# Four sums over partitions and a row's spread, made on four column groups of TensorE in place of the whole array

### What is the reference?

```python
deg = jnp.sum(A, axis=0) + jnp.sum(A, axis=1) - jnp.diagonal(A)
d_inv_sqrt = jnp.where(deg > 0, jax.lax.rsqrt(deg), 0.0)
L_norm = d_inv_sqrt[:, None] * (jnp.diag(deg) - A) * d_inv_sqrt[None, :]
_, U = jnp.linalg.eigh(L_norm)
agg = jnp.einsum('mn,bnd->bmd', U.T, features)
h = jax.nn.relu(agg @ W1 + b1)
out = jnp.einsum('nm,bmd->bnd', U, h @ W2 + b2)
```

### Which lines change?

The four sums and the spread are each made by four products in place of one. Each has 128x32 weights (32 columns of ones, or a unit column broadcast 32 wide), the same moving data, and writes 32 partitions of the same bank. The signal is raised by the last of the four. The matrix-vector product is as it was.

```diff
             def unit(k):
-                return ident[:, (k + 1) % P:(k + 1) % P + 1].to_broadcast([P, P])
+                return ident[:, (k + 1) % P:(k + 1) % P + 1].to_broadcast([P, 32])
+
+            def everywhere(into, weights, column):
+
+                for q in range(4):
+                    m = pe.matmul(into[32 * q:32 * q + 32, :], weights, column, start=True, stop=True)
+                return m
...
-                pe.matmul(bank[0][:, 0:2], ones[:, 0:P], xn[:, 0:2], start=True, stop=True).then_inc(norm_ps, 1)
+                everywhere(bank[0][:, 0:2], ones[:, 0:32], xn[:, 0:2]).then_inc(norm_ps, 1)
...
-                    pe.matmul(bank[2][:, 0:2 * j], unit(k), lapw[:, t0, N:N + 2 * j], start=True, stop=True).then_inc(rowz_ps, 1)
+                    everywhere(bank[2][:, 0:2 * j], unit(k), lapw[:, t0, N:N + 2 * j]).then_inc(rowz_ps, 1)
...
-                pe.matmul(bank[4][:, 0:1], ones[:, 0:P], xn[:, 2:3], start=True, stop=True).then_inc(tail_ps, 1)
+                everywhere(bank[4][:, 0:1], ones[:, 0:32], xn[:, 2:3]).then_inc(tail_ps, 1)
...
-                pe.matmul(bank[3][:, 0:1], ones[:, 0:P], xp[:, 0:1], start=True, stop=True).then_inc(vy_ps, 1)
+                everywhere(bank[3][:, 0:1], ones[:, 0:32], xp[:, 0:1]).then_inc(vy_ps, 1)
...
-                pe.matmul(bank[2][:, 4 * NB:4 * NB + 1], ones[:, 0:P], xp[:, 1:2], start=True, stop=True).then_inc(vp_ps, 1)
+                everywhere(bank[2][:, 4 * NB:4 * NB + 1], ones[:, 0:32], xp[:, 1:2]).then_inc(vp_ps, 1)
...
-            pe.matmul(bank[2][:, 0:2 * j], unit(STEPS), lapw[:, NT - 1, N:N + 2 * j], start=True, stop=True).then_inc(rowz_ps, 1)
+            everywhere(bank[2][:, 0:2 * j], unit(STEPS), lapw[:, NT - 1, N:N + 2 * j]).then_inc(rowz_ps, 1)
```

### What does the profiler show before the change?

One profiled execution on the slowest core, in us unless ns is written; L12 is line 12 of the kernel. 1 busy time (PEld: TensorE's weight loads), 2 busy tenths in 40 slices (PEclk: granted clock), 3 DMA queues, 4 the chain that ended last, 5 costly groups with the idle time before them and its releaser, 6 DMA issues.

```text
span 5218.5 us, 76031 instructions
## 1 busy us (share of the span) xinstructions
PE 3302.7 (63%) x18918; PEld 2330.4 (45%) x18918; DVE 4171.1 (80%) x26705; ACT 1070.2 (21%) x4761; POOL 362.2 (7%) x1807
## 2 busy tenths in 40 slices
PE   6888888878887777777776764656722232234148
PEld 4556665666666666666663221222212232223124
DVE  7666666777777888888888999999977888988956
ACT  1111111222222222222221123433301200200001
POOL 1111111111111111100000000000000000000000
PEclk5555555555555555555557777878955555656669
DMA  2000000000000000000000000000000000000001
GB/s 65 1 1 1 1 1 1 2 1 1 2 1 1 1 1 1 1 1 1 1 1 1 1 1 1 1 1 1 1 1 1 0 0 0 0 0 0 0 0 33
DMA packets 20810, 17.51 MB, mean 3 GB/s; under 512 B 6544, under 2 KB 16784, under 8 KB 20368
## 3 DMA queue, kind: packets, MB, share of 16 engines
q1 hardware_dynamic: 20368, 12.65, 0.9%
HBM read 8.41 MB, written 4.20 MB: 2 GB/s over the span
## 4 chain that ended last, share of the span: by engine, by line
DVE 61%; PE 30%; issue 6%; ACT 1%; SPq 0%; DMA 0%; POOL 0%; DVEq 0%
PE bank L591 10%; PE bank L603 6%; PE bank L595 3%; PE bank L574 3%; DVE qp L1384 2%; DVE ycol L1017 2%; DVE dif L1746 2%; PE bank L586 2%; DVE tau_row L1033 2%; DVE ts L1049 2%; DVE qp L1371 2%; DVE jcol L1041 2%; DVE gated L1031 1%; DVE lapw L1052 1%; DVE pcol L1029 1%
## 5 line engine op out<-in xcount | busy, mean ns | idle before, releaser
L591 PE MATMUL bank<-lapw,hid 128*32 128x160 f32 (+3 forms) x10200 | 660.4, 421 | 59.1 <-DVE lapw L990 16.2
L662 PE MATMUL bank<-hid,rows 128*128 128x512 f32 (+1 forms) x504 | 318.2, 797 | 275.8 <-ACT dif L397 273.6
L591 PEld LDWEIGHTS bank<-lapw,hid 128*32 128x32 f32 x10200 | 394.7, 162 | 184.2 <-DVE lapw L1052 82.2
L603 PE MATMUL bank<-xp,ones 128*128 128x1 f32 x1020 | 298.9, 362 | 278.6 <-DVE xp L1041 278.6
L601 PE MATMUL bank<-xp,ones 128*128 128x1 f32 x1020 | 298.9, 362 | 185.4 <-DVE xp L1023 185.4
L603 PEld LDWEIGHTS bank<-xp,ones 128*128 128x128 f32 x1020 | 255.3, 311 | 322.1 <-DVE xp L1041 322.1
L601 PEld LDWEIGHTS bank<-xp,ones 128*128 128x128 f32 x1020 | 255.3, 311 | 229.1 <-DVE xp L1023 229.1
L360 ACT ACTIVATE swap<-vcols 128x4 f32<-128x4 f32 (+3 forms) x510 | 105.5, 207 | 1148.6 <-DVE xp L1023 1148.6
L662 PEld LDWEIGHTS bank<-hid,rows 128*128 128x128 f32 x504 | 117.1, 239 | 468.4 <-ACT dif L397 299.6
L574 PE MATMUL bank<-xn,ones 128*128 128x2 f32 x1020 | 299.2, 363 | 18.6 <-DVE xn L970 17.3
L595 PEld LDWEIGHTS bank<-lapw,ident 128*128 128x128 f32 x956 | 240.2, 313 | 157.9 <-issue 157.9
(11 more groups left out here) (752 smaller groups left out, 7994.1 us busy)
## 6 DMA issues: line engine op xcount, KB each, us to landing
out_x<-xs SPq DMA_DIRECT2D x16, 256.0 KB, 3.0
lapw<-in_adj SPq DMA_DIRECT2D x1, 1024.0 KB, 5.6
bias_rows<-in_L_gnn_bg SPq DMA_DIRECT2D x8, 64.0 KB, 6.0
hid<-pair SPq DMA_DIRECT2D x32, 1.0 KB, 1.7
bias_rows<-in_L_gnn_b SPq DMA_DIRECT2D x4, 64.0 KB, 5.8
wg<-in_L_gnn_Wg SPq DMA_DIRECT2D x2, 64.0 KB, 4.9
wg<-in_L_gnn_W SPq DMA_DIRECT2D x2, 64.0 KB, 4.5
dif<-in_L_gnn_Wih SPq DMA_DIRECT2D x1, 0.5 KB, 6.4
```

What stands on the lines that cost most here:

```text
L591: m = pe.matmul(bank[1][32 * q:32 * q + 32, 0:(T + 1) * 32].rearrange("p (u i) -> p u i", i=32), acols[:, t, k:k + 1].to_broadcast([P, 32] ...
L603: pe.matmul(bank[2][:, 4 * NB:4 * NB + 1], ones[:, 0:P], xp[:, 1:2], start=True, stop=True).then_inc(vp_ps, 1)
L662: m = pe.matmul(bank[4 * h + q][:, 0:cols_], wih_t[:, p - 1, q * P:(q + 1) * P], hid[:, b0:b0 + nb, t:t + (nw - 1) * p + 1:p], start=True, ...
```

### How fast was the old version?

| What | Value |
|---|---|
| median of 3 runs | 5219.31 us (5218.76 to 5219.66) |
| the profiled execution | 5220.33 us, span 5218.5 us |
| PE busy | 3302.7 us, 63% of the span |
| PEld (weight loads) busy | 2330.4 us, 45% |
| DVE busy | 4171.1 us, 80% |
| ACT busy | 1070.2 us, 21% |
| chain that ended last | DVE 61%, PE 30%, issue 6% |
| L591 / L603 / L595 / L574 on that chain | 10% / 6% / 3% / 3% |
| granted TensorE clock, 200 to 2700 us | 0.50 |

### What did the forecast say?

It took the latency of chained small operations between VectorE and TensorE over 510 steps as the bound, not throughput. Savings of 69, 32 and 32 us sum to 133 us, giving 5085 us, range 5040 to 5130.

### Faster or slower?

The edit saved 3.3% of the run time.

The changed kernel takes 5047.75 us (5047.06 to 5048.43) against 5219.28 us beside it: ratio 0.9671, 95% interval 0.9655 to 0.9688, so 171.5 us less. The prediction was 5085 us with a range of 5040 to 5130.

What follows compares the result with a forecast made beforehand.

Steps and rivals of the forecast that it cites:

- The length of a narrow product: Norm sum at one live tile: eight narrow load-and-pass pairs taken as 0.32 us, at most 0.44, against 0.58 at full width.
- The opposite case that the prediction named: Narrow pairs after the wait cost 0.10 us, not 0.055; eight take 0.8 against 0.58; about 5290 us; slower had chance 0.04.
- The wait for v.p: Three live tiles: VectorE waits for this sum but is busy until 0.07 us before its end; at most 0.12 us returns.
- The spread: Three live tiles: loads start 0.38 us after the matrix-vector product's last narrow load; same column groups remove the gap, returning 0.15 us.
- Four and three tiles together: 127 steps of four live tiles and 128 of three, at 0.27 us each, give 69 us.
- Two tiles: 128 steps with two live tiles, where both paths are close, at 0.25 us each give 32 us.
- One tile: 127 steps with one live tile, the chain running through the norm sum, at 0.25 us each give 32 us.
- more overlap on VectorE: Throughout the changed loop: if VectorE overlapped its operations more than assumed, the saving would be about 170 us.

### Why the prediction held, and which of its terms were off

The main cause: the products got shorter. A full-width float32 sum or spread is two 128x128 weight loads and two passes, about 0.58 us from start to end when nothing stands in front; as eight narrow pairs it is 0.28 to 0.29 us. With two groups of 64 it is 0.38 us and the kernel takes 5070.5 us, between 5047.8 and 5219.3. Three of the five products are awaited, and with only these three (v.p, norm and spread) on column groups the kernel took 5046.3 us: the whole gain. The tail and v.y sums gave nothing.

*The length of a narrow product.* I estimated 0.32 us, from eight 128x32 loads that span 0.20 us in the matrix-vector product with one live tile, and bounded it by 0.44. It measured 0.29. The opposite case that the prediction named, 0.10 us per narrow pair and about 5290 us, did not come: eight pairs take 0.28, 0.035 us each. (Two figures of the prediction do not follow from its own terms. Eight pairs at 0.8 us in place of 0.58 would add 0.22 us to each of 510 steps, about 5330 us and not 5290; and with 0.44 us for a narrow norm sum, 0.14 us saved on each of 255 steps beside the 69 us at four and three tiles, the saving would be about 105 us and not 95.) The Trainium skill, in "TensorEngine Tiling (Array Packing)", section "Key Properties", says that different tiles can execute their loads and matmuls in parallel; the trace agrees, with eight loads of 0.14 us each inside 0.20 us. By the rule in the Trainium skill's "TensorE: Matmul & The Clock Gate", section "LDWEIGHTS (loading the stationary operand)", a load takes its number of columns divided by 1.2, in ns, so the same 256 columns would cost about 213 ns either way, an estimate by that page. Here they span 0.50 us as two loads and 0.20 us as eight, and the measurement decides.

*The wait for v.p, said to return at most 0.12 us.* This term was too small. I took VectorE to be busy until the end of the row that reads an accumulator. In the changed kernel the operation that uses v.p starts together with that read, 0.08 us after the start of the reduction before it (it was 0.28 before): 0.20 us were there to have. With v.p alone on column groups only 0.15 us per step came back with four and three tiles (5173.5 us in all), since the matrix-vector product then stood in TensorE's queue behind the full-width norm sum. With the norm sum narrow too, 0.18 and 0.19 us came (5114.6 us).

*The spread, said to return 0.15 us.* The wait was the right one; the size held with four tiles and was too small with three. Alone it returned 0.16 us with four and 0.19 us with three tiles (5163.2 us in all). The same habit made it too small: the prediction counted from the end of VectorE's operation before it (0.13 us by its rows, taken as 0.15), but in the changed kernel the next operation starts 0.14 us after the start of that one, against 0.35 us before, so 0.21 us were there. The gap of 0.38 us that stood before the spread's loads with three tiles was seen rightly and is gone; the first loads now begin 0.44 us before the matrix-vector product ends. Where the width changes, the next loads begin only 0.07 us before the modelled end of the last pass (the full-width spread behind the narrow product, and a full-width tail sum behind a narrow spread); between products of one width (the tail sum behind the spread, in either kernel) they begin 0.23 us before it. The Trainium skill, in the same section "Key Properties" of "TensorEngine Tiling (Array Packing)", says that a change of tiling mode drains TensorE, and the trace agrees. But with groups of 64 the gap of 0.38 us is back and a three-tile step is only 0.023 us longer than with groups of 32, so what VectorE feels is the end of the spread, not the gap alone. Whether removing the gap alone, at full width, would have been enough for this product was not run.

*Four and three tiles together, said to return 0.27 us per step:* 0.339 and 0.387, so 93 us and not 69.

*Two tiles, said to return 0.25 us:* 0.346, so 44 us and not 32. The prediction took both paths of a step, the one through the norm sum and the one through v.p, the matrix-vector product and the spread, to be equally long, and priced the step by the norm sum. But the second path was 0.08 us longer. With v.p alone a step fell from 4.670 to 4.591 us and with the spread alone to 4.592: each stops at the length of the norm path. The norm sum alone returned 0.009 us. With all of them the second path falls below the norm path, and that one shortens by the 0.267 us that it shortens with one tile: 0.079 + 0.267 = 0.346. With groups of 64 the same sum gives 4.591 - 0.193 = 4.398 us, and 4.399 was measured.

*One tile, said to return 0.25 us through the norm:* 0.267, and with the norm sum alone on column groups 0.25 us came there and under 0.01 us elsewhere (5186.0 us in all). The step named the right wait.

In sum 171 us against 133. The prediction had put 170 us on "more overlap on VectorE". That overlap came, but it explains only the 24 us at four and three tiles; 12 us are the two-tile term and 2 the one-tile term. All misses are on the side of too little: caps on two waits that were too tight, and two paths taken as equal of which the longer had 0.08 us to lose first.

### What carries over to other kernels?

For a sum over partitions or a spread that somebody waits for, the time from start to end counts, not the busy time: in this kernel four column groups of 32 in place of one full-width product halved it (0.58 to 0.28 us), though the instructions were four times as many. Find which products are awaited before changing all of them: here two of five gave nothing. The three others gave 132 us when their three single runs are added up but 172 together, mostly since one path could shorten only until the other one became the longer. When a wait is capped by "the other engine is busy until then", take the cap from how closely that engine starts its next operation elsewhere, not from the end that its row shows.

### What did the runs show that I had not expected?

Bringing 256 float32 weight columns took 0.50 us as two loads, 0.30 as four and 0.20 as eight, with no loss for more instructions down to 32 columns.

In the changed kernel VectorE's operation behind the norm's accumulator read is recorded as starting together with the read (both 1500.36). It doesn't use the value that is read, and the read's 0.08 us did not delay it.

A product that nobody waits for can still cost. With v.p alone on column groups, the full-width norm sum held up the matrix-vector product behind it, though with four and three tiles the norm's own result was not awaited: 0.15 us of a step came back, and 0.18 and 0.19 once the norm sum was narrow too. Whether the length of the norm sum or the change of width behind it did this is not shown.

The busy time of TensorE's matmuls fell by 829 us of 3303, and the granted clock of the changed stage stayed at 0.50, the lower of its two levels (1.2 GHz), before and after.
